# A recommender tower on eight cores: low weights of layer 2 moved from GpSimd to VectorE, gathered rows split in two parts, chunk 1 laid out by sample, last relu and sum in halves, early top matmuls moved inside

### Which function is being tuned?

```
for idx, (W, b) in enumerate(params):                 # W: 39 x fields_of_xk x 128
    z = relu(einsum('bhd,bkd,hks->bsd', x0, xk, W) + b)
    if idx != 2:
        xk = z[:, :64, :]; direct.append(z[:, 64:, :])
    else:
        direct.append(z)
logit = sum(concatenate(direct, axis=1), axis=-1)     # 64 + 64 + 128 = 256 per sample
h = maximum(concatenate([logit, dense_ctx]) @ W_top1 + b_top1, 0)    # 272 -> 512
h = maximum(h @ W_top2 + b_top2, 0)                                  # 512 -> 256
y = h @ W_top3                                                       # 256 -> 1
```

### Which lines change?

It does six things.

1. The low weights of layer 2 are made by VectorE, behind the turn of chunk 1 and ahead of group 5, and no longer by GpSimd.
2. The ten gathers of a chunk count in two parts. ScalarE rounds the first eight (EARLY) when these have landed and VectorE takes their rest; for the last two VectorE makes both the rounded copy and the rest.
3. Chunk 1 is laid out with the column b*16 + d: its copy to `turned` reads with d and b swapped, and the sums over d of chunk 1 read neighbouring columns.
4. The last relu (step (2,1)) is two instructions of 256 columns, and so is the last sum, 16 samples each.
5. `top_early` stands ahead of group 43 on TensorE (ENDS[4] + TOP_AFTER), and waits for `direct_ready` 5 and `summed` 4.
6. KEEP_BUSY is 0: the function `keep_busy` is not called.

```diff
+EARLY = 8
+TOP_AFTER = 3
+KEEP_BUSY = 0
...
+        def rows_of(c):
+            return emb[c][:, :].rearrange("p (j d) -> p d j", d=DIM)
...
-                                            bass.IndirectOffsetOnAxis(rows[:, c, j:j + 1], 0)).then_inc(gathered[c], 16)
-
-            part = slice(SPLIT_ENDS[1], SPLIT_ENDS[2])
-            pool.wait_ge(w_high_ready, 2)
-
-            pool.wait_ge(parts_low, CHUNKS)
-            pool.tensor_tensor(w_low[:, part, :], w_split[:, part, :], w_high[:, part, :], ALU.subtract).then_inc(w_low_ready[2], 1)
+                                            bass.IndirectOffsetOnAxis(rows[:, c, j:j + 1], 0)).then_inc(gathered[c] if j < EARLY else gathered_last[c], 16)
...
             def high_rows(c):
-                act.wait_ge(gathered[c], 16 * GATHERS)
+                act.wait_ge(gathered[c], 16 * EARLY)
...
-                act.activation(parts[:, :, 0:GATHERS], emb[c][:, :].rearrange("p (j d) -> p d j", d=DIM), ACT.Copy).then_inc(parts_high, 1)
+                act.activation(parts[:, :, 0:EARLY], rows_of(c)[:, :, 0:EARLY], ACT.Copy).then_inc(parts_high, 1)
...
+                if s == len(STEPS) - 1:
+
+                    for n in range(2):
+                        cut = slice(n * N // 2, (n + 1) * N // 2)
+                        act.activation(direct[s % 2][:, cut], z[s % Z_SLOTS][:, cut], RELU, bias=small[:, BIAS + layer:BIAS + layer + 1]).then_inc(direct_ready, 1)
+                    return
...
+            def low_rows(c, first, last):
+                nc.vector.tensor_tensor(parts[:, :, LOW_SLOT + first:LOW_SLOT + last], rows_of(c)[:, :, first:last], parts[:, :, first:last], ALU.subtract).then_inc(parts_low, 1)
+
+            def turn(c):
                 dve.wait_ge(parts_high, c + 1)
...
-                dve.wait_ge(parts_low, c + 1)
+                low_rows(c, 0, EARLY)
+                dve.wait_ge(gathered_last[c], 16 * (GATHERS - EARLY))
+                nc.vector.tensor_copy(parts[:, :, EARLY:GATHERS], rows_of(c)[:, :, EARLY:GATHERS]).then_inc(parts_high_last, 1)
+                dve.wait_ge(parts_high_last, c + 1)
+                low_rows(c, EARLY, GATHERS)
+                dve.wait_ge(parts_low, 2 * (c + 1))
                 nc.vector.transpose(blocks[:, :], parts[:, :, :].rearrange("p d j -> p (d j)").bitcast(fp32)).then_inc(blocks_ready, 1)
...
-                nc.vector.tensor_copy(turned[:, :], blocks[:, :]).then_inc(turned_ready, 1)
+                if c == CHUNKS - 1:
+
+                    nc.vector.tensor_copy(turned[:, :].rearrange("p (b d) -> p b d", d=DIM), blocks[:, :].rearrange("p (d b) -> p b d", b=SUB)).then_inc(turned_ready, 1)
+                else:
+                    nc.vector.tensor_copy(turned[:, :], blocks[:, :]).then_inc(turned_ready, 1)
...
-            low_rows(1)
             turn(1)
+            part = slice(SPLIT_ENDS[1], SPLIT_ENDS[2])
+            dve.wait_ge(w_high_ready, 2)
+            nc.vector.tensor_tensor(w_low[:, part, :], w_split[:, part, :], w_high[:, part, :], ALU.subtract).then_inc(w_low_ready[2], 1)
...
-            sum_dims(len(STEPS) - 1)
+            sum_last()
...
             def top_early():
...
-                pe.wait_ge(direct_ready, len(STEPS) - 1)
-                pe.wait_ge(summed, len(STEPS) - 1)
+                pe.wait_ge(direct_ready, 5)
+                pe.wait_ge(summed, 4)
...
+                if n == ENDS[4] + TOP_AFTER:
+                    top_early()
...
-            top_early()
-            pe.wait_ge(direct_ready, len(STEPS))
+            for _ in range(KEEP_BUSY):
+                keep_busy()
+            pe.wait_ge(direct_ready, len(STEPS) + 1)
             nc.tensor.matmul(h2_sum, ones[:, :], bt2[:, :], start=True, stop=False)
-            pe.wait_ge(summed, len(STEPS))
+            pe.wait_ge(summed, len(STEPS) + 1)
```

More of the change, by code:

```diff
@@ L187, in tower @@
         gathered = [sem(f"gathered{c}") for c in range(CHUNKS)]
+        gathered_last = [sem(f"gathered_last{c}") for c in range(CHUNKS)]
         parts_zero = sem("parts_zero")
@@ L190, in tower @@
         parts_high = sem("parts_high")
+        parts_high_last = sem("parts_high_last")
         parts_low = sem("parts_low")
@@ L405, in _ @@
         def _(dve):
-            def low_rows(c):
+            def low_rows(c, first, last):
+                nc.vector.tensor_tensor(parts[:, :, LOW_SLOT + first:LOW_SLOT + last], rows_of(c)[:, :, first:last], parts[:, :, first:last], ALU.subtract).then_inc(parts_low, 1)
+            def turn(c):
                 dve.wait_ge(parts_high, c + 1)
-                nc.vector.tensor_tensor(parts[:, :, LOW_SLOT:LOW_SLOT + GATHERS], emb[c][:, :].rearrange("p (j d) -> p d j", d=DIM), parts[:, :, 0:GATHERS], ALU.subtract).then_inc(parts_low, 1)
-            def turn(c):
-                dve.wait_ge(parts_low, c + 1)
+                low_rows(c, 0, EARLY)
[4 more added lines that the diff above has]
+                dve.wait_ge(parts_low, 2 * (c + 1))
                 nc.vector.transpose(blocks[:, :], parts[:, :, :].rearrange("p d j -> p (d j)").bitcast(fp32)).then_inc(blocks_ready, 1)
@@ L466, in low_part, with by_sample @@
                 nc.vector.tensor_tensor(low[:, n % LOW_SLOTS, 0:u], raw_d[:, 0:u], high[:, n % HIGH_SLOTS, 0:u], ALU.subtract).then_inc(low_d_ready, 1)
+            def by_sample(ap, c):
+                return ap.rearrange("p (b d) -> p b d", d=DIM) if c == CHUNKS - 1 else ap.rearrange("p (d b) -> p b d", b=SUB)
             def sum_dims(s):
@@ L472, in sum_dims, with sum_last @@
                 nc.vector.tensor_reduce(out=logits[part, layer // 2, c * SUB:(c + 1) * SUB],
-                                        in_=direct[s % 2][part, :].rearrange("p (d b) -> p b d", b=SUB), op=ALU.add, axis=AXIS.X).then_inc(summed, 1)
+                                        in_=by_sample(direct[s % 2][part, :], c), op=ALU.add, axis=AXIS.X).then_inc(summed, 1)
+            def sum_last():
+                s = len(STEPS) - 1
+                for n in range(2):
+                    cut, half = slice(n * N // 2, (n + 1) * N // 2), SUB // 2
+                    dve.wait_ge(direct_ready, s + 1 + n)
+                    nc.vector.tensor_reduce(out=logits[:, 1, BATCH - SUB + n * half:BATCH - SUB + (n + 1) * half],
+                                            in_=by_sample(direct[s % 2][:, cut], CHUNKS - 1), op=ALU.add, axis=AXIS.X).then_inc(summed, 1)
             nc.vector.memset(parts[:, :, :].bitcast(fp32), 0.0).then_inc(parts_zero, 1)
@@ L481, in _ @@
             nc.vector.tensor_tensor(w_low[:, 0:SPLIT_ENDS[1], :], split_banks, w_high[:, 0:SPLIT_ENDS[1], :], ALU.subtract).then_inc(w_low_ready[1], 1)
-            low_rows(0)
             turn(0)
@@ L570, in group, with keep_busy @@
                 (whole_group if x in WHOLE_NO else high_group)(x)
+            def keep_busy():
+                nc.tensor.matmul(banks[:, 6, :], w_high[:, 0, :], high[:, 0, 0], start=True, stop=True)
             def top_early():
```

### What did one profiled run look like?

One profiled execution on the slowest core, in us unless ns is written; L12 is line 12 of the kernel. 1 busy time (PEld: TensorE's weight loads), 2 busy tenths in 40 slices (PEclk: granted clock), 3 DMA queues, 4 the chain that ended last, 5 costly groups with the idle time before them and its releaser, 6 DMA issues.

```text
span 124.3 us, 1356 instructions; the slowest of 8 cores (122.5 to 124.3 us)
## 1 busy us (share of the span) xinstructions
PE 93.8 (75%) x296; PEld 58.4 (47%) x296; DVE 79.5 (64%) x77; ACT 54.2 (44%) x65; POOL 76.9 (62%) x51
## 2 busy tenths in 40 slices
PE   0000002998309999999899999999999999969991
PEld 0000002642005547446565668668687686838740
DVE  1003145781899679399599849999999999403101
ACT  0044706620225931064806492679663946402200
POOL 2487877773680078034685967699979999870000
PEclk9999999999985599888889999999999999999559
DMA  3899930275376779877860000000000000000000
GB/s 19 169 258 356 309 90 8 47 190 136 103 193 178 217 163 285 265 212 216 212 179 2 0 0 3 0 0 3 0 5 0 0 0 0 0 0 0 3 5 0
DMA packets 6523, 11.89 MB, mean 96 GB/s; under 512 B 1649, under 2 KB 2162, under 8 KB 6386
## 3 DMA queue, kind: packets, MB, share of 16 engines
q1 hardware_dynamic: 5730, 11.62, 33.6%
q0 software_dynamic: 640, 0.17, 1.9%
q10 hardware_dynamic: 144, 0.00, 0.1%
HBM read 4.97 MB, written 0.00 MB: 40 GB/s over the span
## 4 chain that ended last, share of the span: by engine, by line
PE 51%; DVE 17%; issue 12%; DMA 7%; ACT 5%; POOLq 3%; SPq 1%; POOL 1%; DVEq 1%; ACTq 0%
PE banks L538 20%; DMA x<-in_split 7%; PE banks L556 6%; PE banks L547 5%; PE banks L548 5%; PE banks L528 5%; DVE raw L458 4%; DVE turned L416 4%; POOLq L117 3%; PE banks L619 3%; DVE whole L445 3%; DVE banks L458 2%; DVE low L466 2%; ACT high L350 2%; PE banks L616 2%
## 5 line engine op out<-in xcount | busy, mean ns | idle before, releaser
L316 POOL TENSOR_TENSOR low<-raw,high 128x1024 fp32r<-128x1024 f32 x22 | 52.2, 2400 | 22.2 <-ACT high L350 21.0
L538 PE MATMUL banks<-whole,w_whole 128*128 128x512 f32 (+1 forms) x76 | 38.2, 637 | 0.8 <-DVE whole L445 0.8
L350 ACT ACTIVATE high<-raw 128x1024 fp32r<-128x1024 f32 x22 | 23.3, 1060 | 23.5 <-DVE raw L458 23.0
L445 DVE TENSOR_TENSOR whole<-x,banks 128x1024 f32<-128x1024 f32 (+2 forms) x22 | 23.1, 1068 | 6.7 <-PE banks L538 3.4
L458 DVE TENSOR_TENSOR raw<-x,banks 128x1024 f32<-128x1024 f32 x22 | 26.3, 1210 | 0.0
L547 PE MATMUL banks<-high,w_high 128*128 128x512 f32 x56 | 23.7, 424 | 0.4 <-ACT high L350 0.4
L301 POOL DMA_INDIRECT emb<-in_tables,rows x20 | 19.0, 952 | 6.0 <-issue 5.1
L538 PEld LDWEIGHTS banks<-whole,w_whole 128*128 128x128 f32 (+1 forms) x76 | 15.2, 204 | 15.7 <-issue 14.7
L548 PE MATMUL banks<-high,w_low 128*128 128x512 f32 x56 | 22.3, 398 | 0.0
L556 PE MATMUL banks<-low,w_high 128*128 128x512 f32 x56 | 21.3, 466 | 1.0 <-POOL low L316 1.0
L522 PE MATMUL banks<-turned,pick_r 128*128 128x512 f32 x2 | 1.5, 766 | 25.8 <-DVE turned L416 25.8
(11 more groups left out here) (41 smaller groups left out, 58.3 us busy)
## 6 DMA issues: line engine op xcount, KB each, us to landing
x<-x SPq DMA_DIRECT2D x52, 128.0 KB, 2.6
x<-in_split SPq DMA_DIRECT2D x1, 1024.0 KB
wt<-in_wt SPq DMA_DIRECT2D x2, 512.0 KB
x<-in_split SPq DMA_DIRECT2D x1, 768.0 KB
w_whole<-in_whole SPq DMA_DIRECT2D x1, 512.0 KB
x<-in_w_rev SPq DMA_DIRECT2D x1, 420.0 KB, 5.7
w_whole<-in_w SPq DMA_DIRECT2D x1, 420.0 KB, 7.0
emb<-in_tables,rows POOLq DMA_INDIRECT x20
```

What stands on the lines that cost most here:

```text
L316: pool.tensor_tensor(low[:, n % LOW_SLOTS, 0:u], raw[:, k % RAW_SLOTS, 0:u], high[:, n % HIGH_SLOTS, 0:u], ALU.subtract).then_inc(low_p_re ...
L350: act.activation(high[:, n % HIGH_SLOTS, 0:u], product, ACT.Copy).then_inc(high_ready, 1)
L445: nc.vector.tensor_tensor(whole[0:m, k % WHOLE_SLOTS, 0:u], lhs, rhs, ALU.mult).then_inc(whole_ready, 1)
L538: ins = nc.tensor.matmul(z_of(x), w_whole[0:m, WHOLE_AT[layer, t], :], whole[0:m, k % WHOLE_SLOTS, u], start=(g == 0 and u == 0), stop=(x ...
```

### How long did it take before?

| | |
|---|---|
| runs of the kernel before | 125.88, 125.82, 125.26 us; median 125.82 |
| the profiled execution | 125.97 us |
| its spans by core | 124.1, 122.6, 123.9, 122.5, 123.5, 124.3, 124.2, 124.0 us |
| its mean granted TensorE clock by core | 0.922 to 0.930 of full speed |
| busy on core 5, of 124.3 us | TensorE 93.8, VectorE 79.5, GpSimd 76.9, ScalarE 54.2 |

### Did it help?

Faster: a run takes 5.2% less time than it did.

| | before | with the change |
|---|---|---|
| runs beside each other, median | 125.69 us (125.26 to 125.88) | 119.07 us (118.11 to 119.58) |
| the profiled execution | 125.97 us | 118.11 us |
| its spans by core | 122.5 to 124.3 us | 114.4 to 116.5 us |
| its mean granted clock by core | 0.922 to 0.930 | 0.970 to 0.971, on core 5 1.000 |

The ratio is 0.948, 95% interval 0.941 to 0.955: 6.6 us faster. Some executions count as slow, with the cores of one die longer at a lower clock; the medians have them in, the ratios and their intervals leave them out. The prediction was 119.9 us, in a range of 118.2 to 122.2. The profiled execution is the fastest of the runs, 1.0 us under the median. Its slowest core is core 7; rows are of core 7 where no other is named.

The account below looks back on a forecast made before the run. TensorE's dense block from 37 to 110 us was taken to bound the kernel, with its late start and its end. Terms -3.3 - 0.5 + 0.3 + 1.8 - 4.2 = -5.9 gave 119.9 us, range 118.2 to 122.2.

Parts of the forecast that it names:

- GpSimd held up the copy: Chunk 1's copy to `turned` waits on GpSimd's low weights; moving these to VectorE takes away 3.65 us.
- TensorE back at 34.04: Before chunk 1's layouts, TensorE resumes at 34.04 instead of 37.36: -3.3 us, with ends of -2.9 and -4.1.
- The subtraction hidden: Between turn and group 5, VectorE's 2.34 us for the low weights hide under TensorE's layouts by 0.6 us or more.
- signs of being wrong: Among them: TensorE standing for `whole` or `high` between 37 and 50 us.
- The clock in front: At chunk 1's layouts and first half group, less idle time may keep the clock full: -0.5 us taken.
- +0.3 for more time at 0.81: The 0.81 clock stretch, 51 to 66 us, may begin sooner with an earlier start: +0.3 us taken, up to 0.8.
- The early top part, +1.8 us: Ahead of group 43 it delays TensorE 2.9 us and spares a 1.1 us wait: z is 1.8 us later.
- The end, -4.2 us: From z to the end of layer 2's logit products, 5.4 us at mostly full clock instead of 9.6.
- (a): The clock falls in front and at the end: 123.3 us, chance 0.07; in one place 121 to 122.2, chance 0.16.
- (b): VectorE becomes late for groups 5 to 10 and TensorE stands 0.5 to 1.5 us: 120.4 to 121.4 us, chance 0.08.
- (c): DMA traffic, not GpSimd, held chunk 1's copy, which stays at 4.08 us: 123.2 us, chance 0.03.
- (d): The middle's reduced clock of 0.81 does not end, making TensorE's work from 66 us slower: 130.2 us, chance 0.04.

Follow-up runs that it names:

- u1_pool_low: The changed kernel with the low weights of layer 2 back on GpSimd: 122.44 us, ratio 0.976.
- o1_dve_low: The kernel before with the low weights of layer 2 on VectorE as its only edit: 122.77 us, ratio 0.969.
- u34_whole_end: The changed kernel with the old column order of chunk 1 and one relu and one sum at the end: 119.42 us, ratio 0.956.
- b0_before: The kernel before, run once more unchanged for its clock on this chip: 125.69 us in its one run.
- u5_top_end: The changed kernel with the early top part back behind the last low product: 121.11 us, against 118.83 for the change.
- o5_top_inside: The kernel before with the early top part ahead of group 43 as its only edit: 124.70 us, ratio 0.987.

### Why was the prediction right, and where not?

The time came out in the range and the way that was forecast, and the two main mechanisms (GpSimd in the way, the shorter end) are shown. One term of the sum was mis-sized by nearly its own amount, and that the forecast of 5.9 us comes within 0.7 of the 6.6 measured is in part luck, as the last sum shows.

**GpSimd held up the copy.** Right, shown by both `u1_pool_low` and `o1_dve_low`: 3.6 and 3.9 us.

**TensorE back at 34.04.** It was 33.41 in the profile, 33.0 to 34.6 in both. The copy with a step took 0.60 us for the 0.65 put down, well under the 1.02 of a sum with the same step. The Trainium skill ("VectorE: DVE Perf Modes", Mode 2x_2P) gives such a copy two elements per cycle if its outermost dimension is even; by that it would have stayed at 0.43. The trace does not agree: it took 0.59 or 0.60 on every core of the two profiles, and 0.43 in `o1_dve_low` and `u34_whole_end`, which read neighbours. The two small instructions took 0.18 and 0.19 for 0.17. The rest is group 4, which left VectorE free at 30.4 and not 31.25; why it was done sooner is not shown.

**The subtraction hidden.** Right on 14 of the 16 cores of the two profiles: 2.29 us for 2.34, and no wait of TensorE for a product between 37 and 50 us. The two cores at full clock in front do wait there, for a high part, 0.33 us (core 5 above) and 0.13. A wait at this place was one of the signs of being wrong; it is small, and takes back a part of what the clock gives.

**The clock in front.** Taken as -0.5 between "stays" and "falls". It falls on 14 of 16 cores, mostly for 3.4 us instead of 6.8, so the gain is a shorter fall and not its absence. As an estimate: from the resume to z `b0_before`, which has no 0.81, takes 72.1 us in the median of its cores, and the five cores of the change without a fall inside take 73.0 to 73.7; that is 0.9 to 1.5 more where the early part alone makes 1.8, so 0.3 to 0.9 was gained in front. The layouts take 3.5 and 3.9 us on the two cores that kept their clock, 0.5 to 0.9 less than the 4.4 before (the prediction has 4.2 for these; the earlier trace rows give 37.36 to 41.76). The +0.3 for more time at 0.81 was a term for something that did not come.

**The early top part, +1.8 us.** This step failed in its size. The length (2.9), the wait that goes (1.1) and the lack of a new wait were right: 13.46 us from its start to z, and 11.8 (100.16 to 111.96 before) + 2.9 - 1.1 gives 13.6. What I had not seen is that these three microseconds of 64-column products lower the clock themselves, in the middle of dense work: 1.58 us more on 11 of 16 cores, and on none of the 24 cores of the three kernels in which the part is spread. The term should have been +3.4.

**The end, -4.2 us.** The mechanism was right, and the mean of full and half clock too careful: 4.65 us for the 5.1 worked out for full clock and the 5.4 taken, so -4.9. Both edits have a share in it: without the halves it is 5.26 us at full clock (`u34_whole_end`), with the early top part back at the end 8.0 to 10.5 (`u5_top_end`).

**The sum.** On the slowest cores of the two profiles: -3.95 in front, +1.03 between the resume and z, -4.93 at the end, -7.85; the spans say 124.3 - 116.5 = 7.8. The middle term would be about 3.4 if the profile of before had not had 15 us at 0.81 and a longer fall in front. The first is some 2.8 us as an estimate, 0.19 x 15; in the median of the cores this profile takes 74.1 us from the resume to z, and `b0_before` without it 72.1. Put against the slowest core of `b0_before` the terms are -4.6, +2.7 and -5.6, -7.5 together.

Against the medians the change is worth 6.6 us for the 5.9 forecast. The misses nearly cancel: +1.6 inside against -0.65 at the resume, -0.75 at the end and -0.3 for the 0.81 that did not come. The rest of the 0.7 us is in no term. The single edits add up to it within their intervals: added to the kernel before 3.9 (low weights) and 1.7 (early part), taken out of the change 0.6 (order and halves) and 0.7 (rows), 6.9 in all. Taken out of the change, the first two are 3.6 and 2.3.

**The rivals.** (a), a fall in front and at the end, came on 2 of 16 cores, where the end took 6.29 us and not 7.7; a fall in front and one inside are the normal case, and the two did not make 123.3 us of it. (b) had a wait on two cores only, of 0.33 and 0.13 us. (c) is out by `u1_pool_low`. (d): the 0.81 did not stay, it was not there. What the Trainium skill ("TensorE: Matmul & The Clock Gate", Part 1) says of a limiter that holds 13/16 while three or more cores of a die run dense matmuls does not agree with these traces, and they decide: TensorE is dense for 60 us on all eight cores, and a clock of 0.81 came in one profile, for 9 to 15 us, and went back to 1.00 under full load.

### What carries over to other kernels?

An elementwise instruction moved between VectorE and GpSimd is priced by what it blocks on the other one, and not by its length alone: here 4.5 us on an otherwise idle GpSimd cost the kernel 3.6 us, since a copy on the path waited for its end, and 2.3 us on VectorE, under TensorE's layouts, cost nothing that shows. Short matmuls moved off the end into a dense stretch can lower the clock of what stands behind them, and are then priced with that: here 2.9 us of them cost 4.5 us of TensorE's time on 11 of 16 cores, and moving them still paid, since at the end they cost more (1.7 to 2.3 us net). With eight cores the slowest sets the time, so a term for the clock is taken from the core that loses most.

### What was not expected of the hardware?

- A copy on VectorE that takes 0.43 or 0.60 us alone took 2.98 to 4.25 us on all cores of the four profiles in which GpSimd's 128x2048 subtraction ran beside it (before, `b0_before`, `u1_pool_low`, `o5_top_inside`), and ended 0.3 to 0.5 us behind that.
- A row of sixteen short passes, 2.9 us, each 0.18 us long with 64 columns, lowered the granted clock from 1.00 to 0.50 although TensorE shows as fully busy; the dense products behind it ran 3.4 us at 0.43 instead of 0.23 us apart, 1.6 us lost, on 11 of 16 cores. Four rows of 0.7 us between dense groups did not, on 24 of 24.
- A fall can move to another place: with the part spread none came inside, and seven of eight cores lost the clock at the end instead. Five unread products in the 1.1 us of idle time kept it there on eight of eight.
- The sum over d of 64x512 took 1.04 us when it read with a step of 32 numbers and 0.68 when it read neighbours (lines 494, at 39.2 and 55.6 us, of the profile after).
